# Rows as two bf16 halves, loaded transposed, and whole rows sent to the experts

### Which function is being tuned?

```python
xf = layernorm(h).reshape(N, C)                     # N = 12544
s = jax.nn.sigmoid(xf @ proj_w.T + proj_b) + expert_bias
probs = jax.nn.softmax(jnp.log(jnp.clip(s, 1e-12)), axis=-1)
topk_w, topk_idx = jax.lax.top_k(probs, 2)          # two experts of eight
topk_w = topk_w / topk_w.sum(-1, keepdims=True)
...
kept_w, kept_pair = jax.lax.top_k(wmat, cap)        # each expert keeps its cap = 3920 best
xe = xf[kept_tok]
g = gelu(jnp.einsum('ecd,ehd->ech', xe, fc1_w) + fc1_b[:, None, :])     # 256 -> 512
oe = jnp.einsum('ech,edh->ecd', g, fc2_w) + fc2_b[:, None, :]           # 512 -> 256
y = jnp.zeros((N, C)).at[kept_tok.reshape(-1)].add((oe * kept_w[..., None]).reshape(-1, C))
sh = gelu(xf @ sh1_w.T + sh1_b) @ sh2_w.T + sh2_b                       # 256 -> 1024 -> 256
return h + sh + y
```

### What does the change do?

- Normalise makes bf16 halves of each row (high by ScalarE, low by GpSimd) and stores both, 512 bf16 numbers, in the bytes of the f32 row; its loop is unrolled; ScalarE rounds the weights, GpSimd subtracts them between rows.
- The shared network and the experts load blocks with a transposing transfer straight into the layout of the first product. TensorE's transpositions, their PSUM tile and the splits after them are gone.
- The buffer xe has rows of 264 numbers: the 256 of a token, then token number, both weights and the first choice. GpSimd sends each token's row to its two experts' slots by indirect writes, 2 for each tile, from three buffers that SyncE fills.
- Up to the ninth block GpSimd, not VectorE, makes the low half of the hidden values, and VectorE does more routing units a step; transpositions gone, four PSUM tiles hold the first product (three before).
- The experts no longer gather: the rows lie in order. GpSimd only adds, and waits for earlier adds only where an expert begins. Absent rows get a number out of bounds, which the add skips.
- The whole of xe (36,864 x 256 f32) is zeroed in 32 pieces during attention; before, only the small table of slots was.

```diff
@@ attend, SyncE
+                    if c == 0 and r % 8 == 3 and known(n, 0, PAIRS):
+                        sp.dma_start(d["xe"][bass.ds(n * (each * 128), each * 128), :].rearrange("(p r) c -> p r c", r=each),
+                                     zero[:].unsqueeze(1).broadcast_to([128, each, C])).then_inc(rinsed.sems[u], 16)
@@ constants and views of the buffers
-ROWS_ALL = EXPERTS * ROOM
-BIASED = 11
+SENT_ROWS = EXPERTS * ROOM
+ROW = C + 8
+ROWS_ALL = -(-SENT_ROWS * ROW // C // 4096) * 4096
+BY_POOL = 9
+def halves_of(d):
+    return d["xf"].bitcast(BF16)
+def sent_rows(d):
+    return bass.AP(d["xe"].tensor, d["xe"].offset, [[ROW, SENT_ROWS], [1, ROW]])
+def row_halves(d, first, count):
+    rows = bass.AP(d["xe"].tensor, d["xe"].offset, [[ROW, SENT_ROWS], [1, ROW]]).bitcast(BF16)
+    return rows[first:first + count, 0:2 * C]
@@ normalise_rows: SyncE, ScalarE, GpSimd, VectorE
+                        sp.wait_ge(xl_ok.sem, xl_ok.at(n + 2))
+                        sp.dma_start(tiles_of(halves_of(d)[rows_of(n + 2), :], GROUP),
+                                     xs[u][:, 0:tiles_in(n + 2)].rearrange("p t k c -> p t (k c)")).then_inc(xf_out.sems[u], 16)
...
+                        act.wait_ge(xf_ok.sem, xf_ok.at(n + 2))
+                        act.wait_ge(xf_out.sems[u], xf_out.at(n, u))
+                        act.activation(xs[u][:, 0:here, 0, :], xf[u][:, 0:here], ACT.Copy).then_inc(xh_ok.sem, 1)
...
+                    if n == 0:
+                        round_weights()
...
+                for n in range(BLOCKS):
+                    here, u = tiles_in(n), n % 2
+                    pool.wait_ge(xh_ok.sem, xh_ok.at(n))
+                    nc.gpsimd.tensor_tensor(xs[u][:, 0:here, 1, :], xf[u][:, 0:here], xs[u][:, 0:here, 0, :], ALU.subtract).then_inc(xl_ok.sem, 1)
+                    if n == 1:
...
-                        dve.wait_ge(xf_out.sems[u], xf_out.at(n, u))
+                        dve.wait_ge(xl_ok.sem, xl_ok.at(n))
@@ shared_network: SyncE, GpSimd, TensorE
-                    sp.dma_start(xin[u][:, 0:tiles_in(n)], tiles_of(d["xf"][rows_of(n), :], GROUP)).then_inc(x_in.sems[u], 16)
+                    sp.dma_start_transpose(xT[u][:, :, 0:cols_of(n)], halves_of(d)[rows_of(n), :]).then_inc(x_in.sems[u], 16)
+                def load_sent(n):
+                    sp.dma_start(xs[n % 3][:, 0:tiles_in(n), 0:C], tiles_of(d["xf"][rows_of(n), :], GROUP)).then_inc(xs_in[n % 3], 16)
+                def reload_sent():
+                    n = loaded[0]
+                    if n < steps:
+                        sp.wait_ge(rows_sent[n % 3], sent_before(n))
+                        sp.sem_inc(passed["sp"], 1)
+                        load_sent(n)
+                        loaded[0] += 1
...
+                    if n >= BY_POOL:
+                        reload_sent()
                     if known(n, 0, steps):
                         sp.wait_ge(yev_ok.sem, yev_ok.at(n))
...
+                    if n >= BY_POOL:
+                        reload_sent()
...
+                for n in range(BY_POOL):
+                    for m in range(chunks):
+                        pool.wait_ge(gh_ok.sem, gh_ok.at(n, m + 1))
+                        if m == 0:
+                            pool.wait_ge(y_ok.sem, y_ok.at(n - 2))
+                        nc.gpsimd.tensor_tensor(gl[n % 2][:, m, :], g32[:, m, :], gh[n % 2][:, m, :], ALU.subtract).then_inc(split_ok.sem, 1)
                     bias(n, n % 2)
+                pool.wait_ge(tables_ready, 2)
+                for n in range(steps):
+                    v, here = n % 3, tiles_in(n)
+                    pool.wait_ge(xs_in[v], 16 * (n // 3 + 1))
+                    nc.gpsimd.tensor_copy(xs[v][:, 0:here, C:], meta[:, n * BLOCK:n * BLOCK + here, :]).then_inc(meta_ok, 1)
+                    pool.wait_ge(meta_ok, n + 1)
+                    for t in range(here):
+                        for k in range(2):
+                            nc.gpsimd.indirect_dma_start(
+                                out=sent_rows(d), out_offset=bass.IndirectOffsetOnAxis(ap=sidx[:, n * BLOCK + t, k:k + 1], axis=0),
+                                in_=xs[v][:, t, :], in_offset=None, bounds_check=SENT_ROWS - 1,
+                                oob_is_err=False).then_inc(rows_sent[v], 16)
...
-                                (w1h[:, x, rows], w1l[:, x, rows], xh[1 - u][:, x, 0:cols], xl[1 - u][:, x, 0:cols]) for x in range(2)]).then_inc(g_ok.sem, 1)
+                                (w1h[:, x, rows], w1l[:, x, rows], xT[1 - u][:, x, 0:cols], xT[1 - u][:, 2 + x, 0:cols]) for x in range(2)]).then_inc(g_ok.sem, 1)
@@ expert_networks: SyncE, GpSimd
+                def load_rows(n, u):
+                    cols = cols_of(n)
+                    sp.dma_start_transpose(xT[u][:, :, 0:cols],
+                                           row_halves(d, n // per_expert * ROOM + n % per_expert * WHOLE, cols)).then_inc(x_in[u], 16)
...
+                    if known(n, 0, steps - 2):
+                        sp.wait_ge(g_ok.sem, g_ok.at(n))
+                        sp.sem_inc(passed["sp"], 1)
+                        load_rows(n + 2, u)
...
                 def position(n, u):
-                    begun = n >= 0 and n % per_expert == 0
...
+                    pool.wait_ge(scaled_ok.sem, scaled_ok.at(n))
+                    if n and n % per_expert == 0:
+                        for k in (n - 2, n - 1):
+                            pool.wait_ge(added[k % 2], moved(k))
+                    for t in range(len(heights(n))):
+                        add(n, u, t)
```

More of the change, by code:

```diff
@@ L613, in attend @@
         m_in, h1_out = transfers("max_in", 4), transfers("h1_out")
-        spare = semaphore(nc, ctx, "p2_slots_zeroed")
+        rinsed = transfers("expert_rows_zeroed")
         def where(i, r):
@@ L637, in _ @@
             def _(sp):
-                for s in (*stacks, tokens_in, h0_in, m_in, h1_out):
+                for s in (*stacks, tokens_in, h0_in, m_in, h1_out, rinsed):
                     s.open(sp)
@@ L736, in _ @@
                 sp.wait_ge(h1_out.sems[1], h1_out.at(IMAGES - 1, 1))
-                sp.wait_ge(spare, 16)
+                for u in range(2):
+                    sp.wait_ge(rinsed.sems[u], rinsed.at(PAIRS - 2 + u, u))
             @block.gpsimd
@@ L1075, in __init__ @@
         self.scores = sb("scores", [GROUP, TILES, EXPERTS]) if source == "sh_" else None
-        self.spare = sb("spare", [GROUP, EXPERTS])
         self.b1, self.b2 = sb("first_b1", [128, hidden // 128]), sb("first_b2", [tile, C])
+def halves_of(d):
[5 more added lines that the diff above has]
+    return rows[first:first + count, 0:2 * C]
 def route(nc, d, networks):
-    shared, expert = networks
-    expert.spare = shared.spare
-    normalise_rows(nc, d, networks, shared.scores)
+    normalise_rows(nc, d, networks, networks[0].scores)
 def feed_forward(nc, d, name, ready, source, out, rows, block, first, count, per, networks, role="experts"):
     if role == "send":
-        shared_network(nc, d, ready, ready.scores, ready.spare)
+        shared_network(nc, d, ready, ready.scores)
     elif role == "experts":
-        expert_networks(nc, d, ready, ready.spare)
+        expert_networks(nc, d, ready)
 def normalise_rows(nc, d, networks, scores):
@@ L1116, in normalise_rows @@
         xf = [sb(f"xf{u}", [GROUP, BLOCK, C]) for u in range(2)]
+        xs = [sb(f"xs{u}", [GROUP, BLOCK, 2, C], BF16) for u in range(2)]
         stats, mv = sb("stats", [GROUP, BLOCK, 6]), sb("mv", [GROUP, BLOCK, 2])
@@ L1137, in positions @@
         def positions(eng, position):
[L1139 to L1144, removed]
+            for n in range(-2, BLOCKS):
                 position(n, n % 2)
@@ L1178, in _, with round_weights @@
             def _(act):
-                for s in (std_ok, xT_ok, zT_ok):
+                for s in (std_ok, xT_ok, zT_ok, xh_ok):
                     s.open(act)
                 act.wait_ge(made, 1)
+                def round_weights():
+                    act.wait_ge(w_in, 16 * 4 * len(networks))
+                    for x, raw in zip(networks, raws):
+                        act.activation(x.w1h[:], raw[0][:], ACT.Copy).then_inc(wh_ok, 1)
+                        act.activation(x.w2h[:], raw[1][:], ACT.Copy).then_inc(wh_ok, 1)
                 def position(n, u):
@@ L1204, in _ @@
             def _(pool):
[L1205 to L1212, removed]
+                xl_ok.open(pool)
+                for n in range(BLOCKS):
[3 more added lines that the diff above has]
+                    if n == 1:
+                        for k, (x, raw) in enumerate(zip(networks, raws)):
+                            pool.wait_ge(wh_ok, 2 * k + 1)
+                            nc.gpsimd.tensor_tensor(x.w1l[:], raw[0][:], x.w1h[:], ALU.subtract)
+                            pool.wait_ge(wh_ok, 2 * k + 2)
+                            nc.gpsimd.tensor_tensor(x.w2l[:], raw[1][:], x.w2h[:], ALU.subtract)
             @block.vector
```

(140 more changed lines are left out.)

104 lines of the change are left out of this document (34 added, 70 removed).

### What does the profiler show before the change?

One profiled execution on the slowest core, in us unless ns is written; L12 is line 12 of the kernel. 1 busy time (PEld: TensorE's weight loads), 2 busy tenths in 40 slices (PEclk: granted clock), 3 DMA queues, 4 the chain that ended last, 5 costly groups with the idle time before them and its releaser, 6 DMA issues. The chain is left out here.

```text
span 3546.9 us, 86280 instructions
## 1 busy us (share of the span) xinstructions
PE 3109.6 (88%) x33433; PEld 2389.7 (67%) x33519; DVE 2468.2 (70%) x5749; ACT 1694.5 (48%) x3391; POOL 2000.9 (56%) x2228
## 2 busy tenths in 40 slices
PE   7989898399999999999996769999987898888896
PEld 6777787288888888888884336666664566555564
DVE  5878877578888888888884757764435575656564
ACT  5666665156666666666664344444432232222231
POOL 2555554256666666666664101057725778777776
PEclk9999998589999999999998889999998999999998
DMA  5666665635464454554552632133424554555444
GB/s 162 197 200 196 208 196 158 152 89 128 113 143 122 118 144 117 128 135 115 136 134 74 201 109 66 60 76 75 75 50 90 88 90 81 87 90 88 78 77 62
DMA packets 387996, 417.47 MB, mean 118 GB/s; under 512 B 99480, under 2 KB 361458, under 8 KB 387156
## 3 DMA queue, kind: packets, MB, share of 16 engines
q1 hardware_dynamic: 334104, 348.17, 36.9%
q0 software_dynamic: 53536, 64.43, 11.3%
HBM read 261.91 MB, written 148.99 MB: 116 GB/s over the span
## 5 line engine op out<-in xcount | busy, mean ns | idle before, releaser
L873 DVE TENSOR_REDUCE p_mx<-p_psS 98x2 f32<-98x390 f32 (+1 forms) x1024 | 527.4, 557 | 0.0
L819 ACT ACTIVATE p_after<-p_psF 98x392 f32<-98x392 f32 x512 | 255.2, 498 | 478.7 <-PE p_psF L965 478.7
L1977 POOL DMA_INDIRECT out<-ex_y,ex_rows x248 | 398.7, 1608 | 149.5 <-DMA out<-ex_y,ex_rows 71.5
L822 ACT ACTIVATE p_probs<-p_psE 98x392 f32<-98x392 f32 x1024 | 450.2, 496 | 0.0
L867 DVE COPY_PREDICATED p_psS<-p_later,p_psD 98x196 f32<-98x196 uint32 x1024 | 330.5, 362 | 118.6 <-PE p_psS L951 110.0
L768 POOL TENSOR_SCALAR_AFFINE_SELECT p_after<-p_after 98x392 f32<-98x392 f32 x512 | 275.1, 537 | 239.5 <-ACT p_after L819 239.2
L772 POOL TENSOR_SCALAR_AFFINE_SELECT p_probs<-p_probs 98x392 f32<-98x392 f32 x512 | 275.1, 537 | 84.7 <-ACT p_probs L822 79.3
L1968 POOL DMA_INDIRECT ex_xin<-scratch_xf,ex_rows x248 | 246.8, 995 | 85.9 <-issue 74.1
L988 PE MATMUL p_psO<-p_probs,p_v 98*32 98x196 f32 x4096 | 279.1, 344 | 2.3 <-POOL p_probs L772 2.2
L1467 ACT ACTIVATE sh_g<-sh_psG,sh_first_b 128x512 f32<-128x512 f32 (+1 forms) x200 | 135.9, 679 | 291.6 <-PE sh_psG L104 281.4
L1444 POOL DMA_INDIRECT scratch_ye<-sh_sent_row,sh_sidx x196 | 197.9, 1010 | 69.9 <-issue 65.7
(11 more groups left out here) (308 smaller groups left out, 9935.0 us busy)
## 6 DMA issues: line engine op xcount, KB each, us to landing
scratch_stack<-p_st SPq DMA_DIRECT2D x64, 784.0 KB, 6.1
p_L<-scratch_stack SPq DMA_DIRECT2D x192, 196.0 KB, 4.3
p_U<-scratch_stack SPq DMA_DIRECT2D x192, 196.0 KB, 4.4
p_x<-in_x SPq DMA_DIRECT2D x16, 1344.0 KB, 11.1
p_x<-in_x SPq DMA_DIRECT2D x16, 1008.0 KB, 9.2
p_K<-scratch_stack SPq DMA_DIRECT2D x64, 196.0 KB, 4.1
p_vraw<-scratch_v SPq DMA_DIRECT2D x32, 392.0 KB
p_vnext<-scratch_v SPq DMA_DIRECT2D x32, 392.0 KB
```

What stands on the lines that cost most here:

```text
L819: act.activation(after[c][:].rearrange("p h t -> p (h t)"), psF[:, 0:4 * TILE], ACT.Exp, scale=DK ** -0.5).then_inc(p_ok.sem, 1)
L822: act.activation(probs[c][:, b, :], psE[:, b, 0:PAIR], ACT.Exp, scale=DK ** -0.5).then_inc(p_ok.sem, 1)
L873: nc.vector.tensor_reduce(mx[g1][:, c, 4 * q1 + 2 * b:4 * q1 + 2 * b + 2], own, AX.X, ALU.max).then_inc(s_max.sem, 1)
L1977: nc.gpsimd.indirect_dma_start(out=d["out"], out_offset=bass.IndirectOffsetOnAxis(ap=rows[w][0:height, at:at + 1], axis=0), in_=y[u][0:hei ...
```

### How long did it take before?

| | |
|---|---|
| time, median of 3 runs | 3555.95 us (3548.3 to 3559.58) |
| the profiled execution | 3548.76 us, span 3546.9 us |
| TensorE busy | 3109.6 us (88%), mean granted clock 0.938 |
| VectorE, GpSimd, ScalarE busy | 70%, 56%, 48% |
| DMA | 417.47 MB, mean 118 GB/s |

### Did it help?

Run time went down by 6.8%.

The changed kernel takes 3308.64 us, the median of 4 runs (3299.67 to 3314.15), against 3552.12 us before (4 runs); the ratio is 0.9316, 95% interval 0.9295 to 0.9336. That is 243.5 us less.

A forecast was written before the change was run, and what follows sets the result against it. The prediction took TensorE's waiting for gathered rows, which GpSimd issues along with the adds, to hold the expert stage, where most was at stake. Its terms: 3556 - 205 - 15 + 20 + 5, about 3360 us, range 3290 to 3450.

The forecast's parts named there:

- What it waits for there is the gathered rows: Expert stage before: TensorE, busy 81.94 of 100 us, waits for rows whose gathers GpSimd issues along with the adds.
- 399 us of adds: Expert stage after: 248 adds of 1608 ns on GpSimd, plus issue gaps, were claimed to be no limit.
- Transpositions at 8% of the rate, some 53 us: Expert stage: 496 transpositions estimated at 8% of TensorE's 690 us at the unheld rate, leaving about 637 us.
- The expert stage, 205 us less: From some 897 us to some 690: 637 us of TensorE's work plus fill, tail and small stalls.
- 15 of small stalls, 15 of fill and 25 of tail: Expert stage after: us added to TensorE's 637 us of work; fill was to shrink from about 35 us.
- The shared stage, 15 us less: TensorE is busy 98.80 of 100 us there; 20 us gained from fewer transpositions, perhaps 5 lost to routing.
- The 20 us for 196 transpositions: Shared stage: taking 196 transpositions off the busy TensorE was claimed to give about 20 us.
- 5 us kept back for tighter routing: Shared stage, first steps: tighter routing was claimed to take back perhaps 5 us of the gain.
- Whole rows: Sending them keeps 196 indirect writes of about 1010 ns, fitting in the shared stage if tables are ready by the ninth step.
- Normalising 20 and zeroing 5 us longer: Ahead of the shared stage: GpSimd's low halves and weights' subtractions cost 20 us; zeroing 38 MB under attention may cost 5.
- The way to slower: Expert stage: transposing transfers of 15 us each make 64 steps take 960 us, the whole about 3640 us; slower given 0.05.

The follow-up runs named there:

- the six traces with the new code: Profiled executions of the changed kernel (3308.64 us) and of its five follow-up runs, which put things back only in the expert stage (3328.09 to 3538.28 us).

### Why the time came within the range, and which steps were off

The forecast was 3360 us (3290 to 3450); 3308.64 us were measured, 243 us less than before where 195 were forecast.

In the traces the terms of the forecast were off the same way, by 14 us in the expert stage, 21 in the shared stage and 8 ahead of it, so no error was hidden by another.

**The main cause.** Before, GpSimd's one queue set the length of the expert stage: 248 gathers of 995 ns and 248 adds of 1608 ns with their issue gaps are 783 us, and with 71.5 us of waiting for its own earlier adds 854.5 us of a stage of 890. The change takes the gathers off that queue and most waits with them; the stage now lasts 670.9 us, with TensorE busy for 99.6 of 100 us in an ordinary stretch and its granted clock at 1.00, where it had been busy for 81.9 at 0.91. Shown by putting back: with gathers that nobody reads the kernel takes 3470.8 us, 162 us more, and the stage 827.9; with GpSimd's old order of waits as well the kernel takes 3538.3 us, 230 us more, and the stage 904.7, although TensorE then has no transpositions and no gathered row to wait for.

The Trainium skill, "DMA: Bandwidth & Descriptors", section "SWDGE vs HWDGE vs iDMA", says that a transfer issued from GpSimd has its descriptors computed in software by GpSimd's own cores, one issued from SyncE by hardware. The trace agrees as far as it goes: a gather of 128 rows keeps GpSimd for 995 ns, while a transposing load of 512 rows stands in SyncE's queue alone, 2064 ns in the median, and takes nothing of GpSimd's time.

**"What it waits for there is the gathered rows"** was what the trace showed (138.7 us of TensorE's idle time), and that GpSimd issues gathers and adds, and waits between the adds, was named with it. But the queue behind them was not added up for the kernel before: the forecast counted 399 us of adds for the kernel after and found no limit there, rightly, but the same sum before, 783 us and 71.5 of waiting for adds, would have stood beside the stage's 890 us and above the 690 that it gave TensorE.

**Transpositions at 8% of the rate, some 53 us:** right in size, 52 us when 496 of them were put back alone (3360.7 us). But it is not a share of the gain that could have been had by itself: with the gathers on GpSimd as well, adding them and the wait between steps' adds changed 3470.8 to 3474.5 us, and the stage 827.9 to 841.0. They began to count in full only when GpSimd's queue no longer bound.

**The expert stage, 205 us less:** 218.8 us. The forecast added 637 us of TensorE's work, 15 of small stalls, 15 of fill and 25 of tail. Work and stalls were right, 650 us from the first product to the last. Fill and tail were too large: the first product starts 5 us after the stage begins (2642.6 against 2637.9), and from the last one to the end it takes 16 us.

**The shared stage, 15 us less, was mis-sized:** it is 36.3 us shorter. The 20 us for 196 transpositions fit: from the first product to the stage's end it took 562.0 us before and 538.0 after, though nothing was put back in this stage to part them from its other changes. Missed was the start: the first product comes 7.3 us after the first transfer instead of 19.7, since it no longer waits for transposition and split; VectorE's part of that split stood behind routing work. Of the 5 us kept back for tighter routing nothing is seen. Whole rows were sent at 1032 ns a tile, inside the stage, as forecast.

**Normalising 20 and zeroing 5 us longer:** together 17.1 us in these two traces. GpSimd's low halves took 2086 ns, half of the 4088 ns that a subtraction of twice the size had taken, as forecast. From attention's last projection product (L1035 before, L1034 after) to the shared stage's first transfer it took 157.0 us before, and 167.8 to 175.0 in the six traces with the new code, so normalising is 11 to 18 us longer. What zeroing costs stays open: that product begins at 1911.8 to 1925.7 us in the six and at 1918.5 before.

**The way to slower**, transposing loads of 15 us each, did not come: after the first product of the stage TensorE waits for no load, so they kept up with steps of about 10 us. (With 960 us for the stage the forecast's own terms give 3630 us, not 3640.) That single waits between steps' adds are harmless without gathers, an expectation of the experiments, was wrong in size: that wait alone costs 19 us (3328.1 us), part of it after the last product, where the last steps' adds wait for those before them.

### What carries over to other kernels?

Add up an in-order queue of indirect transfers over a stage, its instructions, its issue gaps and its waits for its own earlier transfers, before looking at what the compute engine waits for. Leave out its waits for other engines, as with them every sum comes to the stage's length. Where what is left is near the stage's length and above the compute engine's own work, here 854.5 of 890 us against 690, little done to the compute engine is worth anything until the queue is shorter. Writing whole rows to their place while another stage leaves GpSimd idle costs hardly more of its time for each tile than writing a number (1032 ns against 1010), and turns the later gather into a load of rows that lie in order. Gains found by taking one thing out don't add: transpositions worth 52 us alone were worth at most some 13 us of the stage while the queue bound.

### What was not expected of the hardware?

Transposing loads use the DMA engines more than plain ones. In 100 us of the changed kernel's expert stage SyncE's queue moved hardly anything but transposing loads; in the shared stage before it moved plain loads and stores. These are the queue's lines for 3100 to 3200 us after and for 2080 to 2640 us before (packets, MB, time that the packets took as a share of 16 engines' span):

```profile
q1 hardware_dynamic: 23504, 4.95, 26.8%
```

```profile
q1 hardware_dynamic: 37507, 37.22, 27.8%
```

That is 185 GB/s for the time that the engines were busy with it (4.95 MB in 26.8 us) against 239 (37.22 MB in 155.7 us), and packets of 211 bytes on average against 992. The Trainium skill, "Advanced Engine Details and Errata", section "X-Bar Transpose (TRN2)", calls transposing transfers as fast as regular ones; here they were not, and the measurement decides. The page of the profile shows packets under 512 B at 289,385 after and 99,480 before. It cost TensorE nothing that shows: in the expert stage it waits for such a load once, before its first product, as a block of 512 rows is needed only every 10 us.

An add holds GpSimd as long whether it moves its rows or not. From 3000 to 3100 us after, 39 adds took 64.85 us and GpSimd's transfers moved 3.90 MB; from 3100 to 3200 us, 39 took 65.11 us, and 0.04 MB were moved, as rows with a number out of bounds are skipped.
